# A decoder layer on one core: both routing roots ahead of the scatters, q's root behind two stacks, and the norm of the last tiles spread over the leading steps

**Profile.** How to read it: one execution, slowest core, us unless ns; L and a number is a source line. 1 busy time by engine, 2 the same in 40 slices (tenths; PEclk the granted TensorE clock), 3 DMA queues, 4 the chain that set the end, 5 groups by cost and what they waited for, 6 DMA issues and landing times.

```text
span 659.6 us, 12582 instructions
## 1 busy us (share of the span) xinstructions
PE 561.5 (85%) x3867; PEld 484.9 (74%) x3867; DVE 364.0 (55%) x1131; ACT 308.0 (47%) x832; POOL 168.7 (26%) x280
## 2 busy tenths in 40 slices
PE   3899999999999999999876998882719999999940
PEld 2789898999989898989744555451418999999930
DVE  5175656555565656556674567630335556566535
ACT  1454555545464545445433575431225455554523
POOL 4131313131212222024563840106220000000243
PEclk9999999999999999999869899865558999999985
DMA  7640402213040405600000000001210444444214
GB/s 278 210 177 17 168 24 104 86 35 140 32 159 27 164 0 207 255 1 1 0 1 1 3 3 2 1 1 65 96 40 27 164 161 151 184 167 150 71 63 125
DMA packets 18402, 58.74 MB, mean 89 GB/s; under 512 B 3168, under 2 KB 7520, under 8 KB 13760
## 3 DMA queue, kind: packets, MB, share of 16 engines
q1 hardware_dynamic: 14048, 38.00, 15.9%
q10 hardware_dynamic: 1728, 12.58, 5.0%
q0 software_dynamic: 2592, 7.74, 3.4%
HBM read 35.83 MB, written 22.41 MB: 88 GB/s over the span
## 4 chain that ended last, share of the span: by engine, by line
PE 75%; DVE 9%; issue 5%; POOL 4%; ACT 3%; DMA 2%; DVEq 1%; POOLq 0%; SPq 0%; ACTq 0%
PE bank L579 12%; PE bank L581 12%; PE bank L580 12%; PE bank L963 7%; PE bank L636 4%; PE bank L618 4%; PE bank L626 3%; PE bank L791 3%; PE bank L807 3%; PE bank L637 2%; PE bank L617 2%; DVE w_lo L1570 2%; PE bank L736 2%; POOL x_slots L488 1%; PE bank L838 1%
## 5 line engine op out<-in xcount | busy, mean ns | idle before, releaser
L1193 ACT ACTIVATE hT<-bank,b 128x128 f32<-128x128 f32 x152 | 53.1, 368 | 64.0 <-PE bank L963 60.5
L963 PE MATMUL bank<-xgT,w 128*128 128x128 f32 x608 | 75.4, 283 | 3.4 <-ACT hT L1193 1.9
L963 PEld LDWEIGHTS bank<-xgT,w 128*128 128x128 f32 x608 | 72.9, 198 | 4.6 <-ACT hT L1193 2.4
L579 PE MATMUL bank<-xT_hi,wqk_hi 128*128 128x512 f32 x128 | 56.6, 442 | 11.0 <-DVE wqk_lo L1233 11.0
L1089 ACT ACTIVATE xPT<-bank 128x512 f32<-128x512 f32 x64 | 38.1, 598 | 58.0 <-PE bank L791 57.6
L1374 DVE TENSOR_REDUCE xnmax<-bank 128x2 f32<-128x512 f32 x64 | 43.6, 688 | 37.2 <-PE bank L770 36.5
L1242 DVE CUSTOM_DVE_ANT_0 Sm<-bank,mask 128x128 f32<-128x128 f32 (+1 forms) x128 | 40.9, 356 | 34.6 <-PE bank L618 34.4
L1003 ACT ACTIVATE Pr<-Sm,nmax 128x128 f32<-128x128 f32 x64 | 25.8, 403 | 71.0 <-DVE nmax L1242 70.9
L581 PE MATMUL bank<-xT_hi,wqk_lo 128*128 128x512 f32 x128 | 51.3, 401 | 0.0
L580 PE MATMUL bank<-xT_lo,wqk_hi 128*128 128x512 f32 x128 | 51.0, 398 | 0.0
L579 PE MATMUL bank<-w_hi,hT_hi 128*128 128x256 f32 x152 | 45.2, 297 | 4.5 <-DVE hT_lo L1591 4.5
(11 more groups left out here) (215 smaller groups left out, 1518.5 us busy)
## 6 DMA issues: line engine op xcount, KB each, us to landing
w<-in_w ACTq DMA_DIRECT2D x12, 1024.0 KB, 6.2
w_raw<-in_w_attn SPq DMA_DIRECT2D x32, 256.0 KB, 3.6
x_slots<-w SPq DMA_DIRECT2D x8, 1024.0 KB, 5.5
y_slots<-w SPq DMA_DIRECT2D x7, 1024.0 KB, 7.4
w<-in_w SPq DMA_DIRECT2D x4, 1024.0 KB, 7.9
xg<-x_slots SPq DMA_DIRECT2D x20, 128.0 KB
y_slots<-ys POOLq DMA_DIRECT2D x19, 128.0 KB, 2.0
xT_raw<-in_xT SPq DMA_DIRECT2D x2, 512.0 KB, 5.6
```

Source lines behind the costliest of these rows:

```text
L579: mm(out, lh, rh, start=start, stop=False)
L963: last = mm(bank[f % 4][:, 0:P], w1e[:, c, f * P:(f + 1) * P], xgT[:, c, :], start=c == 0, stop=c == DC - 1)
L1193: A(hT[:, f, :], bank[f % 4][:, 0:P], ACT.Gelu_apprx_tanh, bias=b1[:, e, f:f + 1])\
```

**Timings so far.**

| | us |
|---|---|
| median of 3 runs | 655.97 (655.57 to 658.8) |
| profiled execution | 661.33 |
| its span, first to last instruction | 659.6 |
| TensorE busy | 561.5 (85% of the span) |
| VectorE, ScalarE, GpSimd busy | 364.0, 308.0, 168.7 |
| mean granted TensorE clock | 0.913 of full speed |

**Reference program.**

```python
x = layernorm(x + attn(x))            # 16 heads of 128, causal
x = layernorm(x + xattn(x, ctx))      # 16 heads of 16, over the sequence's 256 context rows
x = layernorm(x + ffn(x))             # 8 experts of width 1024, two of them for each token

# xattn: the context is shorter than IMG_LEN + 1, so only the image branch gives rows
q = rms_norm(x @ q_w.T + q_b) * norm_q_w
k = rms_norm(ctx @ k_img_w.T + k_img_b) * norm_k_img_w
v = ctx @ v_img_w.T + v_img_b
out = (softmax(q k^T / 4) v) @ o_w.T + o_b

# ffn
w, sel = top_k(softmax(x @ gate_w + gate_b), 2)
out = sum over the two experts of  w / sum(w) * (gelu(x @ w1[e] + b1[e]) @ w2[e] + b2[e])
```

**Change tried.** GpSimd makes the roots of rounds 0 and 1 one after the other, and only then the three scatters. `q_scale(4, TT)` moves behind the two k stacks of batch 2. At the handover `pv(PAIRS-1, 7)` comes ahead of the transposes of tiles 0 and 1, VectorE evacuates the last probabilities ahead of the norm, and the statistics of tiles 2 and 3 move out of the last step of `soften` to behind `z_low(PAIRS-1, 6)`. `q_unit(1)` moves out of the handover into step 1, with its addition in step 2, its squares and root in step 3 on ScalarE and the inverse in step 4. The statistics of tiles 4 to 7, which stood together in step 1, are made one tile at a time in steps 1, 3, 5 and 6; their root goes to step 7, the inverse to step 8, the norm to steps 8 and 9, transposes to 9 and 10, the q products of batches 2 and 3 to 12 and 14, their additions to 13 and 15, their squares to 14 and 16. Step 0's scores wait for the fourth `xt_evac`, since they write a bank that a transpose of tiles 0 to 3 has used.

```diff
@@ gpsimd
-            q_scale(4, TT)
             pool.wait_ge(s["krs_ready"], 1)
             for b in range(2, B):
                 stack_make(4 * b)
                 stack_make(4 * b + 1)
+                if b == 2:
+                    q_scale(4, TT)
                 stack_make(4 * b + 2)
                 stack_make(4 * b + 3)
...
                 rsqrt(rstd, mv[:, t0:t1, 1], 1.0, LN_EPS, t0, t1)
                 pool.sem_inc(s["rstd_ready"], 1)
-                if r == 0:
-                    scatter(r)
+            scatter(0)
             scatter(1)
             scatter(2)
@@ tensor
                 if i >= 2:
                     pe.wait_ge(s["xmax_ready"], i - 1)
+                elif i == 0:
+                    pe.wait_ge(s["xt_evac"], 4)
...
+            pv(PAIRS - 1, 7)
             xt_unit(0)
             xt_unit(1)
-            pv(PAIRS - 1, 7)
...
-            for n in range(2, 6):
-                stack_half(n)
-            q_unit(1)
-            for n in range(6, 8):
+            for n in range(2, 8):
                 stack_half(n)
...
-                if i in (6, 7):
-                    xt_unit(2 * i - 8)
-                    xt_unit(2 * i - 7)
-                if i in (9, 11):
-                    q_unit((i - 5) // 2)
+                if i == 1:
+                    q_unit(1)
+                if i in (9, 10):
+                    xt_unit(2 * i - 14)
+                    xt_unit(2 * i - 13)
+                if i in (12, 14):
+                    q_unit((i - 8) // 2)
@@ scalar
-            q_squares(2)
-            q_squares(3)
-            q_root(2, 4)
-            norm_root(2, 4, TT)
-
-            A(warm[:, :], eps_rms[:, :], ACT.Exp)
...
-                if i in (6, 7):
-                    xt_evac(2 * i - 8)
-                    xt_evac(2 * i - 7)
-                if i in (11, 13):
-                    q_squares(i - 7)
-                    q_squares(i - 6)
+                if i == 3:
+                    q_squares(2)
+                    q_squares(3)
+                    q_root(2, 4)
+                if i == 7:
+                    norm_root(2, 4, TT)
+
+                    A(warm[:, :], eps_rms[:, :], ACT.Exp)
+                if i in (9, 10):
+                    xt_evac(2 * i - 14)
+                    xt_evac(2 * i - 13)
+                if i in (14, 16):
+                    q_squares(i - 10)
+                    q_squares(i - 9)
@@ vector
-                    if last_pair and st == 7:
-                        rows_stats(2, 4, "var_ready")
...
+            pt_evac(STEPS - 1, 1)
             dve.wait_ge(s["ln_rstd"], 1)
             norm_apply(0, s["x1_ready"])
             norm_apply(1, s["x1_ready"])
-            pt_evac(STEPS - 1, 1)
             z_low(PAIRS - 1, 6)
+            rows_stats(2, 4, "var_ready")
             z_low(PAIRS - 1, 7)
...
-                if i == 0:
+                if i == 2:
                     q_add(1)
-                if i == 1:
-                    rows_stats(4, TT, "var_ready")
+                if i == 4:
                     inverse(qrs[:, 2:4], 4).then_inc(s["qrs_ready"], 1)
-                if i == 3:
+                if i in (1, 3):
+                    row_stats((i + 7) // 2).then_inc(s["ln_stats"], 1)
+                if i in (5, 6):
+                    row_stats(i + 1).then_inc(s["var_ready"] if i == 6 else s["ln_stats"], 1)
+                if i == 8:
                     chained(inverse(rstd[:, 4:TT], 5))
-                if i in (4, 5):
-                    norm_apply(2 * i - 4, s["x1_ready"])
-                    norm_apply(2 * i - 3, s["x1_ready"])
-                if i in (10, 12):
-                    q_add((i - 6) // 2)
+                if i in (8, 9):
+                    norm_apply(2 * i - 12, s["x1_ready"])
+                    norm_apply(2 * i - 11, s["x1_ready"])
+                if i in (13, 15):
+                    q_add((i - 9) // 2)
```

**Forecast.** TensorE was taken to bound the kernel, with gains only where it stands still. Terms -11.45 - 4.7 - 0.7 + 1.1 + 0.6 = -15.15 took the median 655.97 to 640.8 us, range 637 to 646.

**After the run.** Run time went down by 3.4%.

The changed kernel is faster by 3.4% by the ratio, 0.9656, 95% interval [0.9555, 0.9758]; the medians are 635.23 us (of 630.32, 639.19, 640.78 and 631.27) and 655.77 for the kernel before. Forecast were 640.8, range 637 to 646: the direction is right, the gain of the medians is 20.5 instead of 15.15, and the median lies under the range. Two later sets of the same kernel gave 634.36 (ratio 0.9706 [0.9657, 0.9755]) and 633.16 (0.9663 [0.9644, 0.9682]). Its times are spread far more than those of the kernel before (630 to 642 against mostly 654 to 657.5); the ratios leave out disturbed runs, so a median over all runs does not always agree with them.

What follows compares the result with a forecast made beforehand.

Steps and rivals of the forecast that it cites:

- Root before scatters, -11.45: TensorE's wait for tiles 4 and 5 before the second routing transposes goes whole: -11.45 us.
- took 0 and kept 2: Scatters holding up VectorE's round 1 work: priced at 0, with 2 us kept for the range.
- The 1.6 us that the scatters of round 0 had to spare: GpSimd would finish round 0's scatters at 457.8, 1.6 us before round 1's slots at 459.4.
- rival 4: Root not earlier, or scatters become the end: 652.3, chance 0.02; sign: round 0 scatter running when round 1's slots are ready.
- `q_scale` behind the k stacks, -4.7 and -0.7: At step 16 TensorE's wait for the k stack goes, -4.7 us; higher clock up to step 17's transpose, -0.7.
- The spare time of the q stack, 1.3: GpSimd's q stack would be ready 1.3 us before `stack_half(20)` wants it at step 23.
- T + 8.2: GpSimd's q stack done 8.2 us after T, the start of step 16's scores; wanted at T + 9.5.
- Later leading steps, +1.1: Before step 16: same work ending later, +0.7, and four single statistics, +0.4; from nothing to 3 us.
- Handover, +0.6: Self-attention's end to the first leading scores: last q stack made by VectorE at 331.5 instead of 330.90, +0.6 us.
- Rival 3: TensorE at 2.4 GHz from 460 to 470, behind its longest stand: 3.0 us less, 637.8; chance 0.07.
- Rivals 1 and 5: 1: leading steps give second stall back, 644.5, chance 0.17; 5: lower clock holds, steps 17 to 63, 680, chance 0.03.
- Rival 2: Scatters lock VectorE in routing round 1, each wait up to 0.96 us: 642.8, chance 0.05.

Runs made afterwards that it cites:

- the usual run: The changed kernel unaltered, traced in a run of usual speed: 633.66 us.
- the three repeats: The changed kernel run again unaltered, three times for traces: 633.84, 633.18 and 634.24 us.
- root and q: Kernel before with only the second root ahead of the scatters and `q_scale` behind the k stacks; old handover and leading steps: 642.19 us, ratio 0.9791.
- the late products: Changed kernel plus 51 TensorE products that nobody reads, from the third routing transposes on: 631.07 us, ratio 0.9608; second set 632.04, ratio 0.9661.

**Why the prediction was wrong, point by point.**

**Root before scatters, -11.45: right.** -11.55 with that part alone. The rule of the Trainium skill on the shared port (SBUF — State Buffer, "Who interferes with whom"), which spoke against it, came true in part. Beside scatters the traces have 0.73 and 0.17 for the pair and the cast, as at rest, but also 0.96 and 0.36: some 0.2 us for each that was held, where the prediction took 0 and kept 2. The 1.6 us that the scatters of round 0 had to spare were not there: the slots of round 1 came 1.8 before GpSimd was free. One half is that TensorE's part of round 1 sped up (second transposes to ranks 6.19 instead of 7.74), the other that TensorE stood ready for the root (a wait of 0.30), where the prediction had it asking 1.9 later. Four scatters queued, and nothing waited for them. So rival 4 showed its sign, and cost nothing.

**`q_scale` behind the k stacks, -4.7 and -0.7: right in the stand, wrong in the clock.** In the trace with that part alone, -3.9 to step 17 and +0.7 behind it, -3.2 in all: TensorE was idle for 4.7 less, and busy for 1.5 more with the same work (granted clock 0.75 instead of 0.77). Five of its twelve runs came out as forecast, so what the clock gives or takes here differs from run to run. The spare time of the q stack, 1.3, became a wait of 0.30: GpSimd's stack came at T + 8.6 (362.58, T = 354.00) as against T + 8.2, but TensorE at 2.4 GHz asked 1.2 earlier than I had it (355.43 to 362.33 is 6.9, not 8.0).

**Later leading steps, +1.1: the first step that failed, with its sign.** I called it the same work with a later end, plus 0.4 for single statistics in place of two grouped pairs. But they were one group of four, which stood between two maxima with TensorE waiting 1.86 behind it; single ones, a step apart, left a wait of 0.62. Step 17's transpose, awaited near 361.7, came at 355.43. From first scores to step 25 the changed kernel took 35.97 in its first trace and 39.94 in the usual run, against 40.88 with the old leading steps and no stand: -0.9 to -4.9 in place of +1.1 (the three repeats, 38.4 to 38.5, lie between). TensorE was idle there for 5.0 and 4.6, against 5.9, although the eight products of `q_unit(1)` had come in: about 1 us is order. The rest is clock (0.91 and 0.79, against 0.75), and how much of it a run gets was luck as far as the prediction goes.

**Handover, +0.6: small, with the other sign.** Where the clock stays up, 15.54 against 15.90. `q_unit(1)` leaving the way gave 0.8 (15.90 to 15.06); the product ahead of the transposes cost 0.5 (15.06 to 15.54) where I had 1.0.

**Rival 3, the clock comes back in the routing rounds, 3.0 and a chance of 0.07: the second step that failed.** It came true, and for twice as much. I priced only the stretch behind the stand. But TensorE ran at 0.64 and 0.67 ahead of it too (430 to 440, 440 to 450), in a stretch that the stand had made worthless: what TensorE gained there, it stood longer (12.9 for 11.5). Once the root is first, that stretch counts. In the usual run steps 57 to 65 gave 1.40, step 65 to the second transposes 3.47 beyond the stand (31.33 - 16.31 - 11.55), and the next stretch 1.49: 6.4. The change did not have to bring this: with the root alone steps 57 to 65 and the stretch behind them stayed at 11.80 and 19.78, and with root and q the first of them got longer (14.26). The page's row of the granted clock (40 slices of the span, tenths) shows it at a glance. Before:

```profile
PEclk9999999999999999999869899865558999999985
```

Root and q together:

```profile
PEclk9999999999999999999996799967558999999985
```

The changed kernel, first trace:

```profile
PEclk9999999999999999999997999988559999999985
```

The changed kernel, third repeat (634.24):

```profile
PEclk9999999999999999999995999979559999999985
```

With the late products (second run, 628.52):

```profile
PEclk9999999999999999999997999998699999999985
```

The sum by what was measured, for the usual run: -11.55 - 6.4 - 3.2 - 0.9 - 0.4 = -22.5, from some 656 to 633.5; the set with that run has a median of 633.16, the others 634.36 and 635.23. Runs near the 640.8 exist (639.19, 640.55), but none was traced, so what they lose is open; in the changed kernel with the old handover a run of 638.82 had 14.25 in steps 57 to 65.

**Rivals 1 and 5** did not come: the q stack's wait is 0.30, and steps 25 to 57 took 42.87 at clock 1.00. Rival 2 came, but only with the 0.2 us above. By the Trainium skill (TensorE: Matmul & The Clock Gate, "What's actually happening") the lower level is the default and activity lifts it. The traces agree where products that nobody reads were added (with the late products 1.00 in all windows from 450 to 465, where the usual run of the changed kernel has 0.50).

That the clock, and not another order of waits, makes such differences was shown by experiment only behind the third transposes, where added products raised it. For steps 57 to 75, where most of the 6.4 lies, the traces show it: in every traced kernel with the root first and these steps as they were, TensorE was idle for 5.3 to 5.6 us between step 57 and the second transposes, and what differs is how long the same instructions were busy (19.7 us at granted clock 1.00, 26.3 at 0.74 with the root alone, 27.6 at 0.69). For the leading steps it rests on idle times that are nearly the same (4.6 to 5.0) and on the granted clock of the windows. Why the clock falls in steps 57 to 75 with root and q and not with the whole change was not settled.

**What to carry to other kernels.**

A stand hides what lies ahead of it: when it goes, price the stretch before it at the clock and the speed that it can reach, not only the wait itself. Parts of a change that share such a stand do not add up, so test them together with it as well as alone. Small work on an engine that paces a loop costs by where it stands between the loop's steps: four pieces in a row held up TensorE for 1.86 us, and one per step left a wait of 0.62.

**What the runs showed of the hardware.**

The same program on the same chip took 630.6 to 641.7 us, and its time followed the mean granted clock (0.946 to 0.925); the kernel before, with its long stand, stayed mostly within 3 us. With 51 products that nobody reads (some 0.23 us each, 26 in 6.05), TensorE was at 2.4 GHz when the first expert tile came, which then took 5.59 instead of 6.80 us. The same 182 instructions of TensorE were busy for 19.7 us at granted clock 1.00 and for 27.6 at 0.69, with its idle time within 0.2. Scatters of GpSimd (0.96 us each) left VectorE's work as it was in some places (a cast begun 0.23 into one: 0.17) and held it up in others (the cast begun 0.57 into one: 0.36; a pair of `norm_apply` begun 0.40 into one: 0.96 instead of 0.73).
